# Gated MLP with per-batch adapters at the front of a four-block kernel: adapter B rows in one copy, the A product as 24 wide matmuls, the first loads in halves

## What was changed

The B rows are loaded once, into 32 partitions; ScalarE copies the high part to two row groups (two copies per block where there was one of 96 rows), and VectorE subtracts into the third. The A rows are laid out as 128 stationary columns (two matrices, four batches, rank 16), and t for a token half is three matmuls of 512 columns per chunk; batches that don't belong are masked to zero when VectorE gathers t from its four row groups. The three copies of t's rows are written by ScalarE and VectorE from one. The product lands in banks 6 and 7, so that the first half of block 1 waits for none of it. The first x chunk and the first weights come in halves, with their splits and matmuls, the warm-up has 24 matmuls, and in ScalarE's order the B rows of block 0 come ahead of t. Four semaphores are added, and two sets of four, one per query head in the attention, become one each with a computed target.

```diff
-        b_in = at("b_in", 166912, [P, NF, PAIRS, 2, P], F32)
+        b_in = at("b_in", 166912, [PR, NF, PAIRS, 2, P], F32)
         a_in = at("a_in", 125952, [P, B, C * 2, R], F32)
-        t_raw = at("t_raw", 134144, [P, 2, T], F32)
-        a_up = pair("a_up", 142336, 154624, [P, C, 2, PAIRS, 3 * PR])
+        t_raw = at("t_raw", 134144, [PR, 2, T], F32)
+        a_up = pair("a_up", 142336, 146432, [P, 2, C * 2, B // 2, R])
...
+        s_x0, s_w0 = sem("first_x_loaded"), sem("first_w_up_loaded")
+        s_fh, s_fl = sem("first_hi"), sem("first_lo")
...
-        s_e = [sem(f"exp{h}") for h in range(QH)]
+        s_e = sem("exp")
         s_ri = [sem(f"row_inverse{h}") for h in range(QH)]
-        s_pn = [sem(f"prob_ready{h}") for h in range(QH)]
+        s_pn = sem("prob_ready")
...
-        WARM_UP = 32
+        WARM_UP = 24
...
-            load_x(0)
-            load_w_up(0, 0)
+            sp.dma_start(xT[:, 0, halves(0)], ap["xT"][:, 0, halves(0)]).then_inc(s_x0, 16)
+            sp.dma_start(w_up_in[0][:, 0], ap["w_up"][0, :, 0]).then_inc(s_w0, 16)
+            sp.dma_start(w_up_in[0][:, 1], ap["w_up"][0, :, 1]).then_inc(s_wu[0], 16)
+            sp.dma_start(xT[:, 0, halves(1)], ap["xT"][:, 0, halves(1)]).then_inc(s_x[0], 16)
             load_x(1)
...
-                for k in range(3):
-                    sp.dma_start(b_in[k * PR + b % 2 * R:k * PR + (b % 2 + 1) * R, :, b // 2],
-                                 ap["b_up"][chosen[b]].rearrange("o r f w n -> (o r) f w n")).then_inc(s_lora, 16)
+                sp.dma_start(b_in[cut(b % 2, R), :, b // 2],
+                             ap["b_up"][chosen[b]].rearrange("o r f w n -> (o r) f w n")).then_inc(s_lora, 16)
...
-                copy(b_up[r][PAIR_ROWS], b_in[PAIR_ROWS, one(f)].rearrange("p o j w n -> p (o j) w n")).then_inc(s_bh, 1)
-
-            split_x(0)
-            split_w_up(0, 0)
+                rows = b_in[:, one(f)].rearrange("p o j w n -> p (o j) w n")
+                for k in range(2):
+                    copy(b_up[r][part(k)], rows).then_inc(s_bh, 1)
+
+            act.wait_ge(s_x0, 16)
+            copy(x1[0][:, 0, halves(0)], xT[:, 0, halves(0)]).then_inc(s_fh, 1)
+            act.wait_ge(s_w0, 16)
+            copy(w_up[0][0][:, 0], w_up_in[0][:, 0]).then_inc(s_fh, 1)
+            act.wait_ge(s_wu[0], 16)
+            copy(w_up[0][0][:, 1], w_up_in[0][:, 1]).then_inc(s_wuh, 1)
+            act.wait_ge(s_x[0], 16)
+            copy(x1[0][:, 0, halves(1)], xT[:, 0, halves(1)]).then_inc(s_xh, 1)
             split_x(1)
             act.wait_ge(s_a, B * 16)
-            for rows, place in a_up_parts():
-                copy(place(a_up[0]), rows).then_inc(s_ah, 1)
+            for t in range(2):
+                copy(a_up[0][:, t], a_up_rows(t)).then_inc(s_ah, 1)
             for c in range(2, C):
                 split_x(c)
             split_w_up(1, 1)
-            for k in range(4):
-                act.wait_ge(s_traw, k + 1)
-                copy(t_up[PAIR_ROWS, k // 2, halves(k % 2)], t_raw[PAIR_ROWS, k // 2, halves(k % 2)]).then_inc(s_th, 1)
-            act.wait_ge(s_lora, 3 * B * 16)
+            act.wait_ge(s_lora, B * 16)
             split_b_up(0, 0)
+            for t in range(2):
+                act.wait_ge(s_traw, t + 1)
+                for k in (0, 2):
+                    copy(t_up[part(k), :, halves(t)], t_raw[:, :, halves(t)]).then_inc(s_th, 1)
             split_b_up(1, 1)
...
-                dve.wait_ge(s_bh, f + 1)
-                low = b_up[r][part(2)]
-                lo(low, b_in[part(2), one(f)].rearrange("p o j w n -> p (o j) w n"), low).then_inc(s_bl, 1)
-
-            split_x(0)
-            split_w_up(0, 0)
+                dve.wait_ge(s_bh, f * 2 + 2)
+                lo(b_up[r][part(2)], b_in[:, one(f)].rearrange("p o j w n -> p (o j) w n"),
+                   b_up[r][part(0)]).then_inc(s_bl, 1)
...
             split_b_up(0, 0)
+            for t in range(2):
+                dve.wait_ge(s_t, t + 1)
+                for w in range(2):
+                    for j in range(2):
+                        rows = part(2 * w + j)
+                        ins = dve.tensor_tensor(t_raw[:, w, cut(2 * t + j, PT)].rearrange("p (b s) -> p b s", s=S),
+                                                ps[rows, 6 + t, cut(j, PT)].rearrange("p (b s) -> p b s", s=S),
+                                                pair_mask[rows, 0:2].unsqueeze(2).to_broadcast([PR, 2, S]), ALU.mult)
+                ins.then_inc(s_traw, 1)
+            for t in range(2):
+                dve.wait_ge(s_th, 2 * t + 1)
+                lo(t_up[part(1), :, halves(t)], t_raw[:, :, halves(t)], t_up[part(0), :, halves(t)]).then_inc(s_tl, 1)
             split_b_up(1, 1)
...
-                    dve.wait_ge(s_e[h], n)
+                    dve.wait_ge(s_e, n * QH - (QH - 1 - h))
...
             def t_part(c):
-
-                for w in range(2):
-                    for j in range(PAIRS):
-                        out = ps[PAIR_ROWS, 4 + 2 * w + j // 2, cut(j % 2, PT)]
-                        left, right = both(a_up, c, w, j), both(x, c, cut(j, PT))
-                        pe.matmul(out, left[0], right[0], start=c == 0 and j % 2 == 0, stop=False)
-                        pe.matmul(out, left[0], right[1], start=False, stop=False)
-                        ins = pe.matmul(out, left[1], right[0], start=False, stop=c == C - 1 and j % 2 == 1)
-                        if c == C - 1 and j % 2 == 1:
-                            ins.then_inc(s_t, 1)
+                for t in range(2):
+                    for k in range(3):
+                        left, right = a_up[k == 2], x[k == 1]
+                        ins = pe.matmul(ps[:, 6 + t, :], left[:, t, cut(c, 2)].rearrange("p k b r -> p (k b r)"),
+                                        right[:, c, halves(t)], start=c == 0 and k == 0, stop=c == C - 1 and k == 2)
+                    if c == C - 1:
+                        ins.then_inc(s_t, 1)
             pe.wait_ge(s_const, IDENT)
             for _ in range(WARM_UP):
                 pe.transpose(ps[:, 0, 0:P], ident[:], ident[:])
-            for c in range(C):
+            out, left, right = ps[:, 0, :], both(w_up[0], 0, 0), both(x, 0, halves(0))
+            pe.wait_ge(s_fh, 2)
+            pe.matmul(out, left[0], right[0], start=True, stop=False)
+            pe.wait_ge(s_fl, 1)
+            pe.matmul(out, left[0], right[1], start=False, stop=False)
+            pe.wait_ge(s_fl, 2)
+            pe.matmul(out, left[1], right[0], start=False, stop=False)
+            pe.wait_ge(s_wul, 1)
+            up(0, 0, 0, 1, 0)
+            pe.wait_ge(s_xl, 1)
+            for w in range(2):
+                up(0, 0, 1, w, 0)
+            for c in range(1, C):
                 pe.wait_ge(s_xl, c + 1)
-                if c == 0:
-                    pe.wait_ge(s_wul, 1)
                 for t in range(2):
                     for w in range(2):
                         up(0, 0, t, w, c)
                 if c == 1:
                     pe.wait_ge(s_al, 1)
-                if c >= 1:
-                    t_part(c - 1)
+                t_part(c - 1)
             t_part(C - 1)
             pe.wait_ge(s_wul, 2)
             for t in range(2):
                 for w in range(2):
-                    pe.wait_ge(s_traw, t * 2 + w + 1)
+                    if t == 1:
+                        pe.wait_ge(s_traw, w + 1)
                     for c in range(C):
                         up(1, 1, t, w, c)
-                if t == 0:
-                    pe.wait_ge(s_tl, 4)
                 pe.wait_ge(s_bl, t + 1)
                 for half in range(2):
+                    pe.wait_ge(s_th, 2 * half + 2)
+                    pe.wait_ge(s_tl, half + 1)
                     for w in range(2):
                         up_lora(t, t, half, w)
...
-                            pe.wait_ge(s_pn[h], n)
+                            pe.wait_ge(s_pn, n * QH - (QH - 1 - h))
```

More of the change, by code:

```diff
@@ L250, in part, with a_up_rows @@
             return slice(k * PR, (k + 1) * PR)
-        def a_up_parts():
-            for k in range(3):
-                for j in range(PAIRS):
-                    yield a_in[:, cut(j, 2)].rearrange("p b k r -> p k b r"), (
-                        lambda a: a[:, :, :, j, part(k)].rearrange("p c w (b r) -> p (c w) b r", r=R))
+        def a_up_rows(t):
+            return a_in[:, cut(t, B // 2)].rearrange("p b k r -> p k b r")
         def rows_of(a):
@@ L355, in _ @@
             assert SMALL == len(small) + B
-            sp.wait_ge(s_t, 4)
+            sp.wait_ge(s_t, 2)
             load_w_up(2, 0)
@@ L551, in step @@
                     gp.tensor_scalar(prob[:, h, :], prob[:, h, :], row_inv[:, h:h + 1], 1.0, ALU.mult,
-                                     ALU.mult).then_inc(s_pn[h], 1)
+                                     ALU.mult).then_inc(s_pn, 1)
                 if is_step(n, G * B):
@@ L581, in split_w_up @@
                 if is_step(f, 2):
```

(41 more changed lines are left out.)

## The computation

```python
def lora_add(base, inp, A, B):                 # A, B picked by lora_indices
    t = jnp.einsum('bri,bni->bnr', A[...], inp)
    return base + jnp.einsum('bor,bnr->bno', B[...], t) * 0.5
gate = lora_add(x @ W_gate.T, x, A_gate, B_gate)      # 1376 columns, padded to 11 x 128
up   = lora_add(x @ W_up.T,   x, A_up,   B_up)
act  = silu(gate) * up
x = x + lora_add(act @ W_down.T, act, A_down, B_down)
x = x + block2(x)   # routed adapters
x = x + block3(x)   # attention with a paged cache, 8 groups x 8 batches
x = x + block4(x)   # one 512 x 512 matrix per batch
```

## Baseline

| What | Value |
|---|---|
| Median time of three runs | 1437.09 us |
| Span of the profiled execution | 1433.1 us |
| TensorE matmul busy over the span | 1405.0 us (98%) |
| VectorE, ScalarE, GpSimd busy | 72%, 58%, 45% |
| Span held by TensorE in the chain that ended last | 89% |
| B rows: transfers, size, median issue to landing | 24, 176.0 KB each, 12.7 us |
| DMA rate in 20 to 30, 30 to 35, 35 to 40 us | 149, 146, 170 GB/s |
| TensorE busy in 35 to 40, 40 to 45, 45 to 50 us | 2.45, 0.00, 2.02 us |
| Granted TensorE clock there, and in 50 to 55 us | 1.00, 0.63, 0.50, 0.85 |
| ScalarE and VectorE busy in 110 to 130 us | 6.50, 8.79 us of 20 |

### Its profile

One profiled execution on the slowest core, in us unless ns is written; L12 is line 12 of the kernel. 1 busy time (PEld: TensorE's weight loads), 2 busy tenths in 40 slices (PEclk: granted clock), 3 DMA queues, 4 the chain that ended last, 5 costly groups with the idle time before them and its releaser, 6 DMA issues.

```text
span 1433.1 us, 27799 instructions
## 1 busy us (share of the span) xinstructions
PE 1405.0 (98%) x8080; PEld 1230.8 (86%) x8080; DVE 1032.5 (72%) x2312; ACT 834.4 (58%) x2135; POOL 638.8 (45%) x700
## 2 busy tenths in 40 slices
PE   9799999999999999999999999999999999999999
PEld 8588877888888888888888988888889898889987
DVE  4444331987788777877887788778877877887777
ACT  3433311386566657666766676567656666766664
POOL 0000001465555455544555455555555645555542
PEclk9899999999999999999999999999999999999999
DMA  9411211211121113111211021112111211111124
GB/s 190 100 44 46 101 41 64 84 31 30 30 104 30 31 32 104 30 32 32 104 31 30 29 102 29 29 29 103 31 32 32 104 30 32 32 60 30 48 100 177
DMA packets 65115, 84.15 MB, mean 59 GB/s; under 512 B 18741, under 2 KB 58038, under 8 KB 61878
## 3 DMA queue, kind: packets, MB, share of 16 engines
q1 hardware_dynamic: 65078, 83.69, 19.6%
HBM read 81.52 MB, written 2.10 MB: 58 GB/s over the span
## 4 chain that ended last, share of the span: by engine, by line
PE 89%; DVE 5%; issue 2%; SPq 2%; DMA 1%; ACT 1%; POOL 0%; DVEq 0%; POOLq 0%
PE ps L1145 25%; PE ps L1147 24%; PE ps L1146 24%; PE ps L1388 10%; PE ps L1326 2%; PE ps L1306 1%; SPq L347 1%; DMA b_in<-in_b_up 1%; DVE wq_lo L801 1%; DVE prob L1070 1%; PE ps L1162 1%; PE ps L1330 0%; DVE w_lo L801 0%; ACT wq_hi L572 0%; PE ps L1232 0%
## 5 line engine op out<-in xcount | busy, mean ns | idle before, releaser
L551 POOL TENSOR_SCALAR prob<-prob,row_inv 128x640 f32<-128x640 f32 x256 | 211.9, 840 | 260.5 <-DVE row_inv L1078 255.9
L1070 DVE CUSTOM_DVE_ANT_0 prob<-ps,row_mask,neg_scale 128x640 f32<-128x640 f32 x256 | 222.9, 881 | 142.5 <-PE ps L1147 142.5
L757 ACT ACTIVATE prob<-prob,neg_max 128x640 f32<-128x640 f32 x256 | 212.7, 831 | 114.0 <-DVE neg_max L1070 114.0
L801 DVE TENSOR_TENSOR pT_lo<-ps,pT_hi 128x512 fp32r<-128x512 f32 x320 | 206.8, 678 | 2.5 <-ACT pT_hi L572 2.5
L572 ACT ACTIVATE pT_hi<-ps 128x512 fp32r<-128x512 f32 x320 | 170.6, 603 | 32.5 <-PE ps L1388 32.5
L1145 PE MATMUL ps<-wq_hi,xs_hi 128*128 128x512 f32 (+1 forms) x512 | 173.1, 338 | 0.1
L1145 PE MATMUL ps<-kT_hi,qT_hi 128*128 128x320 f32 x512 | 164.8, 322 | 8.3 <-DVE neg_max L1070 6.3
L1146 PE MATMUL ps<-wq_lo,xs_hi 128*128 128x512 f32 (+1 forms) x512 | 172.8, 338 | 0.0
L1147 PE MATMUL ps<-wq_hi,xs_lo 128*128 128x512 f32 (+1 forms) x512 | 172.1, 336 | 0.0
L1388 PE MATMUL ps<-ident,prob 128*128 128x128 f32 x1280 | 161.2, 273 | 1.8 <-POOL prob L551 1.8
L1147 PE MATMUL ps<-kT_hi,qT_lo 128*128 128x320 f32 x512 | 158.6, 310 | 0.0
(11 more groups left out here) (221 smaller groups left out, 3469.8 us busy)
## 6 DMA issues: line engine op xcount, KB each, us to landing
kv_in<-in_kv SPq DMA_DIRECT2D x1024, 32.0 KB, 1.7
wq_in<-in_wq SPq DMA_DIRECT2D x8, 1536.0 KB, 7.4
w_in<-in_w SPq DMA_DIRECT2D x9, 1024.0 KB, 5.2
wo_in<-in_wo SPq DMA_DIRECT2D x8, 1024.0 KB, 4.8
w_up_in<-in_w_up SPq DMA_DIRECT2D x11, 512.0 KB, 3.3
b_in<-in_b_up SPq DMA_DIRECT2D x24, 176.0 KB, 12.7
w_dn_in<-in_w_dn SPq DMA_DIRECT2D x4, 704.0 KB, 4.1
xT<-in_xT SPq DMA_DIRECT2D x4, 512.0 KB, 5.6
```

The source lines that it names most:

```text
L551: gp.tensor_scalar(prob[:, h, :], prob[:, h, :], row_inv[:, h:h + 1], 1.0, ALU.mult, ALU.mult).then_inc(s_pn[h], 1)
L757: act.activation(prob[:, h, :], prob[:, h, :], ACT.Exp, bias=neg_max[:, h:h + 1], scale=-1.0, accum_out=row_sum[:, h:h + 1]).then_inc(s_e[ ...
L801: return dve.tensor_tensor(out, in_, f32(hi), ALU.subtract)
L1070: dve.tensor_tensor_reduce(out=prob[:, h, :].rearrange("p (k n) -> p k n", k=2), in0=ps[:, bank:bank + 2, 0:KHALF], in1=row_mask[u][:].rea ...
```

## Forecast, written ahead of the run

The prediction took the kernel as bound by TensorE (busy 98%), but its front by the B rows' transfer. Block 2 starting at 41.7 instead of 57.06 us gives 1437.1 - 15.4 = 1421.7 us; predicted 1422.0 us, range 1416.0 to 1432.0 us.

## Measured

Run time went down by 0.88%.

The changed kernel takes 1426.27 us (median of four runs, 1423.77 to 1427.16) against 1438.05 us before (1435.56 to 1441.64): 11.8 us less, a ratio of 0.9912 with a 95% interval of 0.9889 to 0.9936. The profiled execution has a span of 1425.2 us, 7.9 us less than before.

The account below looks back on a forecast made before the run.

Parts of the forecast that it names:

- the bound at the front: Front of the kernel: TensorE runs dry at about 37.5 us and waits 10.53 us for block 0's B rows.
- it is kept: After the front: later blocks stay bound by TensorE, so the 15.4 us gained there last to the end.
- the way in which it could have been slower: Attention: 256 waits with computed targets, at 0.1 us each on the path, take 26 us, giving 1447 us; chance of slower 0.05.
- B lands near 24 us and leaves the path: Front: a third of 4.3 MB takes 10 us, so block 0's B rows land near 24 us, off the path.
- The rate of 150 GB/s: Front: transfer rate assumed for the B rows, 4.3 MB in some 29 us, a third in 10 us.
- The stall behind it: Block 0's adapter part: ends near 33 us, after a TensorE stall of 2 to 3 us.
- From there to block 2: Behind block 0's adapter part: ScalarE's longer list delays the first activation to about 41.7 us, where block 2 starts.
- t shortened by 5.9 us: Front, on TensorE: t = x A shrinks from 11.3 us (96 matmuls) to 5.4 us (24 matmuls).
- a start 1.5 us earlier: Front: halves start TensorE near 6.5 us, but x chunk 1's low part comes at 10.7 us; gain 1.5 us, not 3.
- the end of the old stretch at half clock: Front, after the old wait: the half-clock stretch goes away, included in the 15.4 us gained.
- The total: Whole kernel: 1437.1 - 15.4 = 1421.7 us, predicted as 1422.0 us; chance of faster 0.92.

## Afterwards

### Why the prediction was right, and where it was wrong

**Main cause.** The gain of 11.8 us (1438.05 to 1426.27 us) comes from loading adapter B's rows once and not three times. With that part alone in the kernel before, the time was 1423.04 us, a gain of 13.3 us on the 1436.3 us of the kernel before in those runs. With the rows loaded three times in the changed kernel, all else as in the change, it was 1446.35 us, 10 us slower than before. The wide t product and the halves gave nothing that reached the end: TensorE reached the end of its own work earlier, at 31.66 instead of 37.45 us, and waited.

**Right: the bound at the front.** The prediction said that TensorE stood for 10.53 us waiting for B rows behind 24 transfers, and that this is where the time is to be had. Eight transfers brought the rows to ScalarE at 27.69 instead of 45.53 us, and block 2 of the MLP starts at 46.68 instead of 57.06 us.

**Right: it is kept.** It said that the later blocks stay bound by TensorE. The down-projection's adapter starts 10.3 us earlier, and the attention loop takes 1066.6 us against 1066.7. So the way in which it could have been slower, waits in the attention with a computed target, cost nothing that shows there: they are 512 (eight per step, in 64 steps), in the same 1066 us.

**Wrong in one step: "B lands near 24 us and leaves the path".** It landed at 27.69 us and is an 11.89 us piece of the chain that ended last. The rate of 150 GB/s was not the error. With the loads behind B held back until it had landed, 149 GB/s moved from 16 to 24 us, and all but 0.1 MB of B was through by then; but the last of its transfers landed only at 26.18 us, with the DMA engines busy for a fifth of the time from 24 us on. The forecast divided bytes by a rate and had no term for this end (2.2 us). It had none either for the A-down rows that move beside B in the changed kernel (1.5 us, by subtraction).

**The stall behind it was sized too small, in part for that reason.** Block 0's adapter part was to end near 33 us after a stall of 2 to 3 us. It ended at 38.5 us after a stall of 4.39 + 0.31 us. Of these 5.5 us 3.7 are the landing. The rest is between B and the end of the adapter part, where 9 us were forecast (24 to 33) and 10.9 us passed; the adapter part itself ran at half clock and took 2.5 us with the wait of 0.31 us in it, where the next one took 1.1. From there to block 2 the forecast had 8.7 us (33 to 41.7), which held (8.1 us, 38.54 to 46.68). So block 2 started 5 us later than forecast, and the front gave 10.4 us instead of 15.4. With t put ahead of B on ScalarE and VectorE the next adapter part came 2.3 us earlier and the down-projection's 2.7 us, so that much of the loss is the order on the two helpers. This is read from the trace; the times, 1424.62 against 1426.27 us, are too close to show it.

**Wrong in what the parts are worth.** The sum counted t shortened by 5.9 us and a start 1.5 us earlier, which was to bring TensorE's end to 29.8 us. The first happened (t's 24 matmuls are 0.227 us apart). The second did not: the first matmul is at 6.70 instead of 9.47 us, but TensorE then stood 1.7 us for low parts of x, of the first chunk's second half and of the next two chunks, and ended at 31.66 us, 5.8 us earlier than before. With whole loads and 32 warm-up matmuls it ended at 31.47 us, so the halves moved nothing even there. Nor is the shorter t kept. With whole loads block 2 started 0.55 us earlier, not later, and the time was 1427.2 us, the same within its interval. With t as 96 matmuls and the late start, but B once, TensorE did not wait between its first product and block 2, kept its full clock, and began block 2 at 44.85 us, 1.8 us ahead of the complete change. Slow work on TensorE filled the time that it would have spent waiting.

**The clock.** The prediction counted the end of the old stretch at half clock as gained. A new one took its place: after the wait of 4.39 us the granted clock was 0.50 in 35 to 40 us and 0.84 in 40 to 45 us, and 512-column matmuls came every 0.43 us until 41.5 us. With B loaded once in the kernel before, the clock was 1.00 through all of 30 to 50 us. The traces don't put the 1.8 us between the two down to the clock. In both, block 2 starts as VectorE's first product of block 0 ends (44.80 and 46.63 us), and ScalarE's list came to the table load ahead of it at 42.18 us in the one and at 44.01 us in the other, 1.8 us apart. TensorE's own work in the changed kernel ended at about the same moment, 46.57 us, so the clock cost nothing there that shows.

**The total.** Predicted 1422.0 us, measured 1426.27 us; the gain was 11.8 us where about 15.4 were summed, and the time lies in the range of 1416 to 1432 us. In the profiled pair it is 7.9 us: of the 10.3 us at the down-projection 1.7 are lost at the start of the attention, where a stretch at half clock is 7 us long after and 3.5 us before, and 0.7 behind the attention. The first of these differs from profile to profile. From the first turned keys to the first turned probabilities it takes 17.5 us before and 19.1 us after. It takes 17.4 to 17.5 us with B once alone, with t ahead of B, with whole first loads and with the later loads held back, but 19.3 us with B three times; and with t ahead of B and with the later loads held back the clock falls once near the end of the attention instead (0.91 in 1370 to 1390 us). So it need not belong to the change. That is not shown, though, as there is one profile of each kernel, and the kernel before and the one with B once alone both have the short form.

### What to carry to other kernels

Before work is taken from an engine, look at what ends its next wait. Here two thirds of the adapter's B bytes taken out of one queue were worth 13 us. Beside it 5.9 us less TensorE work with a start 2.7 us earlier was worth nothing that shows, as waits took both back. When the wait is gone, the order on the helpers (here t or B first on ScalarE) and the bytes ahead in the queue set the next one; find the smallest part of a change that leaves TensorE busy, and compare it with the whole. Bytes over a rate give when most of a load is through; the last transfer, which the engine waits for, came 2 us later here.

### What the runs showed of the hardware

- Later transfers of a queue can delay earlier ones: eight transfers of 176 KB landed 1.5 us sooner, in one profile of each, when eight of 88 KB and the small ones were issued only after them. The eight's median from issue to landing was 8.9 us then and 9.4 us with them.
- The end of a load can be slow. With nothing behind them the same eight transfers moved at 149 GB/s (16 to 24 us) until 0.1 MB was left, and that took 2.2 us more, at 48 GB/s and a DMA share of 0.20.
- The same 24 transfers, behind first loads that were whole in one kernel and in halves in the other, landed at 45.53 us in one profile and at 53.98 us in another, with 140 and 118 GB/s moved from 16 to 27.7 us and the DMA engines full in both. Kernels that wait for them vary: before, 1433.74 to 1440.58 us over eight runs, and 1444.28 to 1453.36 over five with B thrice in the changed kernel, where the wait for it was longest. With B once alone, where no engine waited for the B rows, four runs were within 0.46 us (1422.99 to 1423.45). That the transfers cause all of the spread is not shown, as the clock in the attention varies too.
- Copies of 32 partitions cost ScalarE what 96 cost: 1.06 us and 1.05 us for 1024 columns. Two row groups in two copies are twice the price of three in one.
